# Second attention of a two-block transformer kernel: two-bank row maxima, one-bank exponentials

## The edit

In the second attention only: one VectorE reduce now takes the row maxima of both heads from two neighbouring banks (3 and 4, or 5 and 6, in turn) and gives 128x2 results; each exponential now takes one head's 512 columns from one bank, and these singles rotate through banks 0, 1 and 2, which the transposes of the maxima share. The value product gathers in bank 7. TensorE no longer issues one pair of maxima products ahead of each pair of scores: after the scores of the first half it issues two pairs, and after those of the second half none. Three banks of the stage that follows are renumbered with the waits that belong to them. Semaphore counts follow: one count per exponential (two a granule), one per two-head reduce.

```diff
--- before.py
+++ after.py
@@ -220,10 +220,10 @@
         CWD = nc.dram_tensor("chosen", (2, E1, 512), F32).ap()
 
 
-        spread_bank, out_bank, turned_bank = (4, 5, 1, 0), (7, 4, 1, 0), (5, 4, 1, 0)
+        spread_bank, out_bank, turned_bank = (4, 5, 1, 0), (6, 3, 1, 0), (5, 4, 1, 0)
 
         def logits_bank(x):
-            return {0: 7, 2: 1}.get(x, 0)
+            return {0: 6, 2: 1}.get(x, 0)
 
         names = """small_loaded later_loaded experts_loaded weights_transposed weights_copied
             rep_ready bd_ready w3_ready w3_copied wr_ready rope_loaded silu_exp silu_ready mod_ready mod_rows_copied
@@ -314,6 +314,17 @@
                 if maxima_known(ng, q) is not None:
                     seq += [("nm", maxima_known(ng, q))]
             small_tasks.append((seq, {t: k for k, t in enumerate(seq)}))
+
+
+        single_tasks = []
+        for q in range(AHEAD[1]):
+            if maxima_known(len(sched[1][0]), q) is not None:
+                single_tasks += [("nm", maxima_known(len(sched[1][0]), q))]
+        for n in range(U * len(sched[1][0])):
+            single_tasks += [("s", n, 0), ("s", n, 1)]
+            if maxima_known(len(sched[1][0]), n + AHEAD[1]) is not None:
+                single_tasks += [("nm", maxima_known(len(sched[1][0]), n + AHEAD[1]))]
+        single_at = {t: k for k, t in enumerate(single_tasks)}
         block = ctx.enter_context(nc.Block())
 
         small_dmas, later_dmas = [], []
@@ -392,7 +403,7 @@
                     b, pair, r = u // PAIRS, u % PAIRS, u % RING
                     sp.wait_ge(s[f"parts_ready{l}"], half_parts[l][b])
                     if u >= RING:
-                        sp.wait_ge(s[f"st_full{l}"], (u - RING + 1) * ng)
+                        sp.wait_ge(s[f"st_full{l}"], (u - RING + 1) * ng * (l + 1))
                     rows, tok, ready = slice(2 * HD * pair, 2 * HD * pair + 2 * HD), slice(S * b, S * b + S), s[f"qk_in_{r}{l}"]
                     for c in range(6):
                         sp.dma_start(KT[c:P:8, r, :], KP[rows, (0, 1, 2, 0, 1, 0)[c], tok]).then_inc(ready, 16)
@@ -540,18 +551,38 @@
                             pe.wait_ge(s[f"nm_copied{l}"], before[1] + 1)
                     return (4, 5, 7)[k % 3]
 
+                def single(task):
+
+                    k = single_at[task]
+                    if k >= 3:
+                        before = single_tasks[k - 3]
+                        if before[0] == "s":
+                            pe.wait_ge(s["exp_done1"], 2 * before[1] + before[2] + 1)
+                        else:
+                            pe.wait_ge(s["nm_copied1"], before[1] + 1)
+                    return k % 3
+
                 def max_pair(v, n):
                     r = v % RING
                     if n == 0:
                         pe.wait_ge(s[f"qk_in_{r}{l}"], 16 * (13, 15)[l] * (v // RING + 1))
                     i, c, _, w = chunks[n]
+                    if l == 1:
+                        k = (v * nch + n) // 2
+                        if k >= 2:
+                            pe.wait_ge(s["mx_reduced1"], k - 1)
+                        for a in range(2):
+                            last = mm(PS[:, 3 + 2 * (k % 2) + a, 0:w], QT[64 * a:64 * a + 64, r, P * i:P * i + P],
+                                      KT[64 * a:64 * a + 64, r, 512 * c:512 * c + w], start=True, stop=True)
+                        last.then_inc(s["mx_full1"], 1)
+                        return
                     banks = [bank_of(("mx", v, n + a)) for a in range(2)]
                     for a in range(2):
                         mm(PS[:, banks[a], 0:w], QT[64 * a:64 * a + 64, r, P * i:P * i + P],
                            KT[64 * a:64 * a + 64, r, 512 * c:512 * c + w], start=True, stop=True).then_inc(s[f"mx_full{l}"], 1)
 
                 def turn_maxima(v):
-                    bank = bank_of(("nm", v))
+                    bank = single(("nm", v)) if l else bank_of(("nm", v))
                     pe.wait_ge(s[f"nm_split{l}"], v + 1)
                     tr(PS[0:48, bank, 0:P // 2].bitcast(BF16), NMP[:, v % 2, :, :, :].rearrange("p a k i -> p (a k i)"), IDB[:, :])\
                         .then_inc(s[f"nm_psum{l}"], 1)
@@ -559,6 +590,12 @@
                 def scores(u, g):
                     half, j, q0 = granules[g]
                     r, n = u % RING, u * ng + g
+                    if l == 1:
+                        banks = [single(("s", n, a)) for a in range(2)]
+                        for a in range(2):
+                            mm(PS[:, banks[a], :], KT[64 * a:64 * a + 64, r, P * j:P * j + P],
+                               QT[64 * a:64 * a + 64, r, 512 * half:512 * half + 512], start=True, stop=True).then_inc(s["st_full1"], 1)
+                        return
                     if n >= 2:
                         pe.wait_ge(s[f"exp_done{l}"], n - 1)
                     diag = l == 0 and j >= 4 * half
@@ -573,7 +610,7 @@
                 def values(u, j):
                     b, pair = u // PAIRS, u % PAIRS
                     mine = [(g, half, q0) for g, (half, jj, q0) in enumerate(granules) if jj == j]
-                    pe.wait_ge(s[f"exp_done{l}"], u * ng + mine[-1][0] + 1)
+                    pe.wait_ge(s[f"exp_done{l}"], (u * ng + mine[-1][0] + 1) * (l + 1))
                     if j == 0 and u:
                         pe.wait_ge(s[f"o_copied{l}"], u)
                     at_v = VPAD + 2 * P * (TB * b + j) + 32 * pair
@@ -581,7 +618,7 @@
                         for a in range(2):
                             c0 = 32 * (2 * half + a)
                             v0 = at_v - 24 if a == 0 else at_v + 8
-                            last = mm(PS[c0:c0 + 32, 6, q0:512], VA[:, v0:v0 + 32], PB[:, 2 * (j % 2) + half, a, q0:512],
+                            last = mm(PS[c0:c0 + 32, 6 + l, q0:512], VA[:, v0:v0 + 32], PB[:, 2 * (j % 2) + half, a, q0:512],
                                       start=j == 0, stop=j == (3 if l == 0 and half == 0 else TB - 1))
                     last.then_inc(s[f"pv_done{l}"], 1)
 
@@ -598,11 +635,19 @@
                     turns(q)
                 for u in range(U):
                     for g, (half, j, q0) in enumerate(granules):
-                        maxima(u * ng + g + AHEAD[l])
+
+                        q = u * ng + g + AHEAD[l]
+                        if l == 0:
+                            maxima(q)
                         if g == 0:
                             pe.wait_ge(s[f"m_in_{u % 2}{l}"], 32 * (u // 2 + 1))
                         scores(u, g)
-                        turns(u * ng + g + AHEAD[l])
+                        if l == 1 and half == 0:
+                            maxima(q)
+                            turns(q)
+                            maxima(q + 1)
+                        else:
+                            turns(q)
                         if half == 1:
                             if j:
                                 values(u, j - 1)
@@ -611,7 +656,7 @@
                         if l == 1:
                             first_batch(U * ng - u * ng - g)
                 values(U - 1, TB - 1)
-                pe.wait_ge(s[f"exp_done{l}"], U * ng)
+                pe.wait_ge(s[f"exp_done{l}"], U * ng * (l + 1))
                 for b in range(B if l == 0 else 0):
                     pe.wait_ge(s[f"dc_ready{l}"], b + 1)
                     for e in range(2):
@@ -623,8 +668,7 @@
                 b, e = g // 2, g % 2
                 pe.wait_ge(s["dc_ready1"], b + 1)
                 if g == 0:
-                    pe.wait_ge(s["mx_reduced1"], U * len(sched[1][1]))
-                    pe.wait_ge(s["nm_copied1"], U)
+                    pe.wait_ge(s["mx_reduced1"], U * len(sched[1][0]))
                 if g == 3:
                     pe.wait_ge(s["g_cwt_copied"], 2)
                 mm(PS[:, spread_bank[g], :], CST[:, C_BLK:C_BLK + P], DCM[:, 0, 4 * e:4 * e + 4, :].rearrange("p c n -> p (c n)"),
@@ -874,9 +918,9 @@
             def down(x, e):
                 n = E1 * x + e
                 if n == 0:
+                    pe.wait_ge(s["g_cwt_copied"], 1)
+                elif n == 1:
                     pe.wait_ge(s["o_copied1"], U)
-                elif n == 1:
-                    pe.wait_ge(s["g_cwt_copied"], 1)
                 else:
                     pe.wait_ge(s["g_y_read"], n - 1)
                 for f in range(FC):
@@ -1022,6 +1066,13 @@
                 def exp(u, g):
                     half, j, q0 = granules[g]
                     n = u * ng + g
+                    if l == 1:
+                        if u or j >= 2:
+                            act.wait_ge(s["pv_done1"], u * TB + j - 1)
+                        for a in range(2):
+                            act.wait_ge(s["st_full1"], 2 * n + a + 1)
+                            A(PB[:, 2 * (j % 2) + half, a, :], PS[:, single_at["s", n, a] % 3, :], ACT.Exp).then_inc(s["exp_done1"], 1)
+                        return
                     act.wait_ge(s[f"st_full{l}"], n + 1)
```

(18 more changed lines are left out.)

## The program it belongs to

```python
q, k, v = split(x @ Wq.T + bq), split(x @ Wk.T + bk), split(x @ Wv.T + bv)   # (B, H, T, 8)
q_stp, k3, v3 = q @ Wqs.T + bqs, k @ Wks.T + bks, v @ Wvs.T + bvs
cross_kv = jnp.cross(k3, v3, axis=-1)
scores = (jnp.einsum('bhqd,bhkd->bhqk', q, k)
          + jnp.einsum('bhqc,bhkc->bhqk', q_stp, cross_kv)) * temp
attn = jax.nn.softmax(scores, axis=-1)
out = jnp.einsum('bhqk,bhkd->bhqd', attn, v)
out = out.transpose(0, 2, 1, 3).reshape(Bx, Tx, Dx)
return out @ Wo.T + bo
```

## The kernel as it stood

| what | value |
|---|---|
| median of 3 runs | 1432.09 us (1425.46 to 1434.84) |
| profiled execution, its own time | 1435.12 us |
| its span in the trace, 20421 instructions | 1432.8 us |
| busy over the span: TensorE / VectorE / ScalarE / GpSimd | 81% / 78% / 60% / 18% |
| the same from 720 to 760 us, inside the second attention | 30.24 / 35.88 / 29.83 / 2.13 of 40 us |
| granted TensorE clock from 720 to 760 us | 1.00 of full speed |
| first and last reduce of the second attention begin at | 619.6 and 988.3 us |
| first exponential of the second attention / start of the last group | 654.15 / 1015.1 us |

### Its profile

How to read it: one execution, slowest core, us unless ns; L and a number is a source line. 1 busy time by engine, 2 the same in 40 slices (tenths; PEclk the granted TensorE clock), 3 DMA queues, 4 the chain that set the end, 5 groups by cost and what they waited for, 6 DMA issues and landing times.

```text
span 1432.8 us, 20421 instructions
## 1 busy us (share of the span) xinstructions
PE 1157.0 (81%) x6774; PEld 610.2 (43%) x6774; DVE 1113.9 (78%) x2347; ACT 859.7 (60%) x1315; POOL 265.0 (18%) x337
## 2 busy tenths in 40 slices
PE   1838888888689888746777777778897999999998
PEld 1502222222467763311111111112575777878786
DVE  7677778773789777478888888886775777777776
ACT  3316666666422222515777777777774778787876
POOL 8140000000000200130000000022032333333323
PEclk9959999999699998867999999999998999999999
DMA  7011111100000000010110101000101121212120
GB/s 197 0 42 30 36 32 35 37 21 8 0 1 0 1 0 0 3 35 17 26 24 23 27 19 28 18 17 5 33 31 53 37 59 30 60 30 60 30 67 22
DMA packets 61232, 42.91 MB, mean 30 GB/s; under 512 B 41063, under 2 KB 50282, under 8 KB 58954
## 3 DMA queue, kind: packets, MB, share of 16 engines
q1 hardware_dynamic: 61130, 41.63, 11.9%
HBM read 23.83 MB, written 1.18 MB: 17 GB/s over the span
## 4 chain that ended last, share of the span: by engine, by line
PE 55%; DVE 26%; issue 9%; ACT 6%; SPq 1%; DMA 1%; POOL 0%; DVEq 0%; ACTq 0%; POOLq 0%
PE PS L584 15%; PE PS L550 11%; DVE NMA L1376 9%; PE PS L727 5%; PE PS L859 4%; PE PS L861 4%; PE PS L860 4%; PE PS L565 3%; ACT HMH L1221 3%; DVE HML L1744 2%; ACT XH L1218 2%; DVE X L1532 2%; PE PS L719 1%; DVE PROD L1488 1%; DVE CMP L1713 1%
## 5 line engine op out<-in xcount | busy, mean ns | idle before, releaser
L1028 ACT ACTIVATE PB<-PS 128x1024 f32<-128x1024 f32 (+1 forms) x448 | 415.4, 932 | 182.5 <-PE PS L565 114.8
L550 PE MATMUL PS<-KT,QT 64*128 64x512 bf16 (+3 forms) x896 | 175.2, 382 | 163.0 <-DVE NMA L1376 114.7
L1376 DVE TENSOR_REDUCE NMA<-PS 128x1 f32<-128x512 f32 x384 | 247.4, 686 | 59.5 <-PE PS L550 56.7
L1744 DVE TENSOR_TENSOR HML<-XH,HMH 128x512 fp32r<-128x512 f32 x256 | 197.6, 785 | 86.4 <-ACT HMH L1221 81.7
L584 PE MATMUL PS<-PB,VA 128*32 128x512 f32 (+3 forms) x1792 | 252.9, 562 | 0.2 <-ACT OT L1042 0.2
L550 PEld LDWEIGHTS PS<-KT,QT 64*128 64x128 bf16 x896 | 50.5, 93 | 416.3 <-DVE NMA L1376 198.2
L1218 ACT ACTIVATE XH<-PS,B 128x512 f32<-128x512 f32 x256 | 181.8, 710 | 46.9 <-PE PS L861 46.8
L1221 ACT ACTIVATE HMH<-PS,B 128x512 fp32r<-128x512 f32 x256 | 183.1, 715 | 0.0
L1376 DVE TENSOR_REDUCE NMB<-PS 128x1 f32<-128x512 f32 x256 | 164.9, 686 | 10.7 <-PE PS L550 10.6
L565 PE MATMUL PS<-QT,KT 64*128 64x512 bf16 (+3 forms) x896 | 164.4, 358 | 2.7 <-ACT PB L1028 2.4
L1996 POOL TENSOR_TENSOR hT<-hT,HX 128x512 f32<-128x512 f32 x64 | 95.9, 1498 | 279.7 <-DVE HX L1753 279.5
(11 more groups left out here) (264 smaller groups left out, 1571.5 us busy)
## 6 DMA issues: line engine op xcount, KB each, us to landing
PB<-chosen SPq DMA_DIRECT2D x16, 1024.0 KB, 5.1
KT<-KP SPq DMA_DIRECT2D x192, 32.0 KB, 2.0
QT<-QP SPq DMA_DIRECT2D x192, 32.0 KB, 2.0
hT<-OT SPq DMA_DIRECT2D x64, 32.0 KB
X<-in_L_attn_x SPq DMA_DIRECT2D x2, 512.0 KB, 5.3
CSV<-in_rope SPq DMA_DIRECT2D x1, 1024.0 KB, 4.7
W<-in_L_ffn_W SPq DMA_DIRECT2D x1, 1024.0 KB, 6.6
W<-in_L_ffn_W SPq DMA_DIRECT2D x4, 256.0 KB, 6.9
```

What stands on the lines that cost most here:

```text
L550: mm(PS[:, banks[a], 0:w], QT[64 * a:64 * a + 64, r, P * i:P * i + P], KT[64 * a:64 * a + 64, r, 512 * c:512 * c + w], start=True, stop=Tr ...
L1028: A(PB[:, 2 * (j % 2) + half, :, q0:512], PS[:, 2 * (n % 2):2 * (n % 2) + 2, q0:512], ACT.Exp, scale=scale)\
L1376: V.tensor_reduce(dst[:, v % 2, a, i:i + 1], PS[:, bank, 0:w], AX.X, ALU.max).then_inc(s[f"mx_reduced{l}"], 1)
L1744: V.tensor_tensor(HML[:, at, :], HMF[:, f, :], HMH[:, at, :].bitcast(F32), ALU.subtract).then_inc(s["g_lo"], 1)
```

## Measured

Faster: a run takes 2.3% less time than it did.

| what | before | after |
|---|---|---|
| median of 4 runs each (one more of the kernel before than above) | 1431.47 us (1425.46 to 1434.84) | 1399.57 us (1398.42 to 1401.50) |
| ratio | | 0.9774 (0.9757 to 0.9792) |
| profiled execution / its span | 1435.12 / 1432.8 us | 1400.09 / 1397.2 us |
| first reduce of the stage to the end of the last | 618.19 to 988.94, 370.8 us | 613.55 to 945.87, 332.3 us |
| of these, the run ahead (to the 25th pair of maxima) | 35.5 us | 27.4 us |

The kernel became 31.9 us faster by the medians: 1399.57 us, where 1383 were forecast. The first reduce of the kernel before began at 618.19 us and not at 619.6, where the first one into NMB began. The stretch with the maxima gave 38.5 us: 8.1 in the run ahead, when only the maxima of the first 24 granules are worked on, and 30.3 in the rest. The last granules, after the maxima are done, cost 8.2 more.

What follows compares the result with a forecast made beforehand. VectorE was taken to set the pace: 128 steps of 2.40 us and 16 closings of 0.3 make 312 us against 369, 57 gained; less 2, 1 and 5 leaves 49, so 1432 - 49 = 1383 us, between 1370 and 1405.

Steps and rivals of the forecast that it cites:

- VectorE paces the kernel: Second attention's maxima stream: VectorE's reduces run almost without pause and set the pace, 2.80 us per two granules before, 2.32 after.
- the wait that was to be hidden: VectorE's 0.26 us wait for TensorE per two granules, which two filled pairs of banks should hide.
- Removed: half the reduces: On VectorE, one 1024-column reduce of 1.16 us replaces two 512-column ones of 1.25 us together.
- The step of a wide reduce: On VectorE, a 1024-column reduce adds 512 columns, 0.53 us, to a 0.63 us reduce: 1.16 us.
- TensorE's order leaves little room, so I take 2.40: Two granules: VectorE's 2.32 us raised to 2.40 because values and scores must fit behind both maxima pairs in TensorE's order.
- the forecast's 2.32: VectorE's time for two granules after the change, if nothing is lost, still setting the pace.
- Both pairs of maxima at one place: TensorE's new order: values and scores must fit behind both maxima pairs, leaving little room; 2.40 us taken instead of 2.32.
- ScalarE has slack: ScalarE, 52.0 us idle beside 142.2 busy; four singles take 2.0 us per two granules, 2.1 with copies, below VectorE.
- The last 24 granules lose about 2 us: End of the second attention, paced by ScalarE: a loss of about 2 us.
- Closing a unit: End of each unit in the maxima stream: 16 closings at 0.3 us each, added to the 128 steps.
- The losses forecast for the next stage (1 us) and as friction (5 us): Deductions from the gain: 1 us for the next stage's changed banks, 5 us for other friction.
- The rival, 3.08 us a step with a reduce in TensorE's way: TensorE waits for a reduce, then VectorE has nothing filled: 36 us more, 1468 us; slower by over 1% given 0.05.

## Looking back

### Why the prediction was right in its direction, and 17 us too hopeful

**The cause of the outcome.** In the main part of the second attention both kernels are paced by a closed loop through TensorE's in-order instruction stream, not by the work of any engine. Two granules, a step, took 2.80 us before: eight value products 0.99, a pair of maxima products 0.37, one head's reduce 0.69, its release 0.14, another maxima pair 0.39, a pair of scores 0.22. They take 2.54 us now: values 0.99, scores 0.37 and 0.04, one head's exponential 0.61, its release 0.14, scores 0.39. The change took the reduce and both maxima pairs out of the loop and put one exponential and one more pair of scores in. 0.26 us less, over the 116 steps that follow the run ahead, is 30 us, and with the order of issue alone put back, four fifths of the gain were gone (1424.09 us). Two other effects cancel: the run ahead, in which only maxima are worked on, became 8.1 us shorter, and the last granules, after the maxima, 8.2 us longer.

**"VectorE paces the kernel": wrong for the main part of both.** This is the step that failed. VectorE's 0.26 us wait for TensorE was taken for a small loss beside a full engine; it was the mark of the loop. In the kernel before, 256 columns less in the one reduce that TensorE waits for made it 36 us faster (1396.06 against 1431.94 us). The same 256 columns less in the other head's reduce gave 7 us, 3.8 of them where the loop runs over both reduces, once a unit. In the changed kernel, half of all reduce columns taken away gave 6 us, though VectorE was its busiest engine, 36.11 of 40 us. These 6 us came from the run ahead, the one part where the changed kernel's reduces run back to back and do set the pace (2.26 us for two). The Trainium skill, Perfetto Trace Analysis, section Identifying the Most-Contended Engine, says to take the engine with the highest occupancy and optimize it first; the measurement decides here, and in the main part it goes against that. The same page's section Optimization Strategy says to find the gaps on the engine and what blocks it; that leads to the loop, since each gap names TensorE.

**Luck in the direction.** "Faster" came true, and the time fell between 1370 and 1405 us, but the two sources named for the gain were not it: the merged reduces were worth 1 to 3 us, and the wait that was to be hidden was a part of a loop that still stands, with another engine in it. Most of the gain hangs on the new order, which the prediction counted as a burden.

**"Removed: half the reduces", as the source of the gain: wrong.** With the two-head reduce split into two again, and all else as changed, the kernel took 1400.54 us, against 1399.57. The step of a wide reduce was right: 1.14 us, for a forecast of 1.16. The price of two narrow ones, 1.25 us, held a short wait for TensorE: in the run ahead of the kernel with the split reduces, two of them take 1.20 us back to back, and a wide one takes 1.13 in the changed kernel. The Trainium skill, Perfetto Trace Analysis, section Optimizing Scalar/DVE Operations, gives about 125 ns of overhead for one VectorE operation on PSUM; these traces show about half of it saved for one operation less (1.20 - 1.13 = 0.07 us), and the measurement decides. The page also says that grouping helps "if the engine is saturated". That condition is met in the run ahead alone, where splitting the reduces cost 1.5 us.

**"TensorE's order leaves little room, so I take 2.40": the term that was mis-sized.** It measured 2.54, and 0.14 us over 116 steps is 16 us. The forecast added up what TensorE does in a step, 1.9 us, and found it below VectorE's 2.32. It never laid out the wait in between: the second head's scores go to the bank that the first head's exponential of the previous granule must leave, both waits stand ahead of both products, and the values stand behind them. With this one exponential 0.2 us shorter the kernel took 1375.71 us; with its sibling shorter by the same it took 1395.94. In the first of these a step takes 2.33 us and the chain lies on VectorE's reduces: the forecast's 2.32 was the next limit, not the one in force.

**"Both pairs of maxima at one place" as a burden: the wrong sign.** The prediction saw the new order as the risk. Most of the gain hangs on it: in the hole that TensorE has while it waits for the exponential, the maxima pairs cost nothing. With the old order put back alone, the kernel took 1424.09 us and its step was 2.76, the loop plus 0.22. Whether the new order would do it on the old banks, where each pair of maxima waits for a reduce, was not run.

**"ScalarE has slack": right, and not enough.** Two singles begin 0.49 us apart and make 2.0 us of work in 2.54; it is the length of one exponential, and not their sum, that stands in the loop. The Trainium skill, the same page and section, gives about 51 ns of overhead for one ScalarE operation on PSUM; two singles at 0.49 against one of 0.93 us for both heads (eight of these ran in 7.52 us) agree with it (0.05 us).

**"The last 24 granules lose about 2 us": they lost 8.2.** They were priced by ScalarE's work. The loop holds in most of them too: ScalarE's groups of four begin at 966.83, 969.37 and 971.91 us, 2.54 apart, after VectorE's maxima are done. The kernel before had, at this point, two pairs of scores in their own banks, and ran eight exponentials without a pause in 7.52 us, 1.88 for two granules. About 0.8 of the 8.2 us are not of this kind: the last eight value products took 1.83 us in place of 1.04, at a granted clock of 0.63 from 980 to 983 us. The changed kernel with split reduces, whose clock was still full there, took 36.4 us for the last granules in place of 37.3.

**The rest.** Closing a unit was taken at 0.3 us. A unit of eight steps takes 20.99 us and took 23.05, which is 0.67 and 0.65 over its steps. Before, the loop ran once a unit over both heads' reduces (1.29 us in place of 0.69); now it runs once a unit over both heads' exponentials, 0.49 us more (the transposed maxima take a turn among the scores' three banks, so the scores then wait for the second one), and once over the copy of the result, 0.15 more. The run ahead, forecast at the common step of 2.40, took 2.26 for two pairs. The losses forecast for the next stage (1 us) and as friction (5 us) did not come: from the table load to the end it takes 414.0 us, where it took 414.8. So the stretch with the maxima fell short of its forecast by 18.5 us (38.5 for 57; 16 of them from the step, 5.5 from the closings) and the last granules by 6, and 7 came back (6 not lost, and 0.8 gained).

**The rival, 3.08 us a step with a reduce in TensorE's way:** it did not happen, since the maxima pairs wait for reduces that are done by then: from 720 to 900 us they show no idle time of TensorE before them. But its form, TensorE waiting for one instruction and running the values after it, is that of the loop that was found; the instruction was an exponential.

### What to carry to other kernels

When an engine is 90% busy and still stops once in every step for the same neighbour, write down the loop before pricing the engine: follow the chain of waits until it comes back to the same line, and add up its pieces. What is in this loop is worth shortening, and little else: 36 us against 7, and 24 against 4, for the same columns. What an in-order engine issues ahead of a blocked product is in the loop, and the same work moved behind, into the hole where it waits, is free as long as it fits there and its buffers are free. Check each part of a stage by itself, since a run ahead and a tail can have other limits than the middle. The cheapest proof is a pair of siblings: shorten the instruction in the loop, and then its twin outside it by the same amount.

### What the runs showed of the hardware

TensorE kept its products in the order of issue: a maxima pair whose buffers were free still held up the scores behind it by 0.22 us a step. The Trainium skill, PSUM — Partial Sum Buffer, section Engine vs sequencer instructions, says that products start and complete in program order, and this trace agrees. A visit to a neighbour costs more than its work: after the reduce or the exponential in the loop, 0.14 us passed before the waiting product began, in both kernels.

The granted clock was 1.00 from 662 to 960 us in the kernel before and from 648 to 960 in the kernel after, at a TensorE busy share of 75% and 85%, so the clock has no part in the steps of 2.80 and 2.54. In the run ahead it was 0.50, the lower of its two levels, in both, with TensorE busy 14.89 of 35.50 us and 15.05 of 27.38. It was back at 1.00 at about 661 and 646 us, after scores and values had joined the maxima. At 0.50 a pair of maxima products stood in the chain with 0.63 us in place of 0.39. In the kernel before this pair was in the run ahead's own loop (0.63 + 0.69 + 0.14 = 1.46 us for two reduces), and in the kernel after the reduces ran back to back beside it. An estimate from these rows: with pairs of 0.39 the kernel before would have gone at the 1.25 us of two reduces there, 30 us in place of 35.5, so some 5 of the 8.1 us gained in the run ahead are time that the lower clock no longer costs.
